# R's token mix made elementwise, one buffer for the first keys' exponentials, and TensorE in the last chunk's chain

### Which function is being tuned?

```python
xn = layernorm(x)                          # x: (32, 512, 256)
# attention, 16 heads of 16, causal, with rotary embedding
Q, K, V = (xn @ W.T + b for W, b in ((Wq, bq), (Wk, bk), (Wv, bv)))
Q, K = rope(Q), rope(K)
weights = softmax(where(causal, Q @ K.T / sqrt(16), -1e9))
attn = (weights @ V) @ Wo.T + bo
# feed-forward with a mix of each token and the one before
x_prev = concat([0, xn[:, :-1]])
xr = mu_r * xn + (1 - mu_r) * x_prev
xk = mu_k * xn + (1 - mu_k) * x_prev
r = sigmoid(einsum('btc,dc->btd', xr, W_r))
k = einsum('btc,dc->btd', xk, W_k)
ffn = r * einsum('btc,dc->btd', square(relu(k)), W_v)
out = x + attn + ffn
```

### What does the change do?

R no longer reads the tokens with two folded weights. ScalarE writes the transposed bank, shifted by one token and multiplied by (1 - mu_r), to a new tile `mix`; VectorE adds the bank multiplied by mu_r; the result is split into `mix_hi` and `mix_lo`, and R is three matmuls per tile and 128 features with the plain weight. K stays folded. The exponentials of the first 128 keys have one buffer instead of two. In the last batch's second chunk the reciprocals go by one DMA to 8 rows of `x_in`, a matmul with a 0/1 matrix spreads them to 128 partitions in PSUM, VectorE normalizes from there, and the product with Wo's second half is made in plain float32 from a reloaded Wo, without a split. The last group's four gathering DMAs are issued by ScalarE. The order table AT is new throughout, and other steps go to VectorE than before (`HELPED`).

```diff
-WEIGHTS = ("q", "k", "v", "f", "f_prev", "r", "r_prev", "c", "o")
+WEIGHTS = ("q", "k", "v", "f", "f_prev", "r", "c", "o")
...
 HELPED = {
+    "mix_lo": (0, 1, 3),
-    "center": (0, 1, 3, 4, 6, 7, 8, 12, 14, 15),
+    "center": (1, 3, 6, 7),
-    "mul_QB": (0, 1),
+    "mul_QB": (0,),
-    "mul_KB": (2,),
-    "normalize": (3, 7),
+    "mul_KB": (0,),
+    "normalize": (1, 2, 4),
-    "split_q_lo": (0,),
-    "split_k_lo": (0, 1, 2),
-    "ksq_lo": (0, 2),
+    "split_q_lo": (0, 1, 3),
+    "split_k_lo": (0, 1),
+    "ksq_lo": (0, 2, 3),
-    "attn_lo": (0, 2, 3, 5, 6, 7),
+    "attn_lo": (0, 1, 2),
...
-        p_first = [sb(f"p_first{i}", [P, GH, S]) for i in range(2)]
+        p_first = sb("p_first", [P, GH, S])
...
-        def p_of(group, kt):
-            return (p_first[group % 2], p_second, p_third, p_last)[kt]
+        p_of = (p_first, p_second, p_third, p_last)
...
+        def mixed_lo(eng, engine, n):
+            eng.wait_ge(mixed_high, n + 1)
+            engine.tensor_tensor(mix_lo[:, :, :], mix[:, :, :], mix_hi[:, :, :].bitcast(F32),
+                                 ALU.subtract).then_inc(mixed_low, 1)
...
+                elif name == "rows":
+                    sp.wait_ge(recip_done[1], B)
+                    sp.wait_ge(full["T0"], B)
+                    sp.wait_ge(full["T1"], B)
+                    sp.dma_start(x_in[0:SLOTS, 0:2, :].rearrange("h b (a t) -> h (b a) t", t=64), sums[1][:, :]).then_inc(rows_in, 16)
...
+            def last_tokens(bank, a0):
+                pe.wait_ge(free["B"], 1)
+                pe.wait_ge(o_in, 16)
+                for half in range(2):
+                    at = P * (a0 + half)
+                    last = nc.tensor.matmul(bank[:, D * half:D * half + D], rec[:, 1, at:at + P], last_o,
+                                            start=False, stop=half == 1)
+                return last
...
-                           "R0": (("r", 1), ("r_prev", 0)), "R1": (("r", 1), ("r_prev", 0)),
+                           "R0": (("r", 0),), "R1": (("r", 0),),
...
+                elif name == "B":
+                    pe.wait_ge(rows_in, 16)
+                    pe.wait_ge(spreads_step, 3)
+                    claim("B", k)
+                    nc.tensor.matmul(bank_of("B", k), spreads[:, :], x_in[0:SLOTS, 0:2, :].rearrange("h b t -> h (b t)"), start=True, stop=True).then_inc(full["B"], 1)
...
-                earlier = group - (2 if kt == 0 else 1)
-                if u in FIRST_UNIT and earlier >= 0:
-                    act.wait_ge(av_done, TT * earlier + kt + 1)
+                if u in FIRST_UNIT and group:
+                    act.wait_ge(av_done, TT * (group - 1) + kt + 1)
...
+                elif name in ("rest_T0", "rest_T1"):
+                    c = int(name[-1])
+                    act.wait_ge(full[name[-2:]], k + 1)
...
+                    nc.scalar.activation(mix[:, c, 1:S], bank_of(name[-2:], k)[:, 0:S - 1], ACT.Copy,
+                                         scale=rest_r[:, c:c + 1]).then_inc(weighted[c], 1)
+                elif name == "mix_hi":
...
+                    nc.scalar.activation(mix_hi[:, :, :], mix[:, :, :], ACT.Copy).then_inc(mixed_high, 1)
...
                 elif name in ("low_T0", "low_T1"):
                     c = int(name[-1])
                     dve.wait_ge(xn_hi[c], k + 1)
+                    dve.wait_ge(weighted[c], k + 1)
                     nc.vector.tensor_tensor(xa_lo[:, k % 2, c, 1:S + 1], bank_of(name[-2:], k),
-                                            xa_hi[:, k % 2, c, 1:S + 1].bitcast(F32), ALU.subtract).then_inc(free[name[-2:]], 1)
+                                            xa_hi[:, k % 2, c, 1:S + 1].bitcast(F32), ALU.subtract).then_inc(low_read[c], 1)
+                elif name in ("mix_T0", "mix_T1"):
+                    c = int(name[-1])
+                    dve.wait_ge(low_read[c], k + 1)
+                    bank, mu = bank_of(f"T{c}", k), mur_sb[:, c:c + 1]
+                    nc.vector.tensor_scalar(mix[:, c, 0:1], bank[:, 0:1], mu, None, ALU.mult)
+                    nc.vector.scalar_tensor_tensor(mix[:, c, 1:S], bank[:, 1:S], mu, mix[:, c, 1:S],
+                                                   ALU.mult, ALU.add).then_inc(free[f"T{c}"], 1)
...
+                elif name == "normalize_last":
...
+                    nc.vector.tensor_tensor(rec[:, 1, :], bank_of("B", 0), num[:, 1, :].bitcast(F32),
+                                            ALU.mult).then_inc(free["B"], 1)
```

More of the change, by code:

```diff
@@ new lines @@
+    "aggr": [22, 97, 178, 342],
+    "rstd": [24, 101, 180, 390],
+    "T0": [52, 127, 248, 701],
+    "T1": [50, 128, 235, 706],
+    "rope_add_q": [95, 179, 412, 869],
+    "rope_add_k": [140, 245, 637, 1022],
+    "split_q": [98, 184, 475, 883],
+    "split_q_lo": [119, 195, 508, 946],
+    "split_k": [145, 259, 661, 1048],
+    "split_k_lo": [149, 299, 709, 1075],
+    "read_V0": [142, 226, 634, 994],
+    "read_V1": [121, 173, 737, 950],
+    "read_K0": [94, 185, 532, 896],
+    "read_K1": [104, 191, 672, 1162],
@@ new lines @@
+    "square": [111, 201, 815, 1234],
+    "ksq_hi": [126, 262, 820, 1406],
+    "ksq_lo": [130, 272, 881, 1415],
+    "read_R0": [148, 302, 757, 1485],
+    "read_R1": [118, 269, 774, 1302],
+    "read_F0": [175, 506, 1080, 1493],
+    "read_F1": [170, 401, 1076, 1490],
+    "load_y": [18, 210, 1002, 1266],
+    "y_bias": [80, 525, 1112, 1481],
+    "y_gate": [218, 659, 1182, 1500],
+    "recip": [491, 627, 794, 976, 1151, 1280, 1430, 1487],
+    "spread": [495, 663, 801, 987, 1154, 1290, 1437],
@@ new lines @@
+    "spread_read": [553, 699, 821, 1030, 1184, 1339, 1461],
+    "rows": [1491],
+    "B": [1504],
+    "normalize_last": [1506],
+    "read_O0": [823, 1124, 1423, 1510],
+    "read_O1": [804, 1120, 1409, 1514],
+    "QA": [75, 156, 333, 816],
+    "QA+": [81, 161, 338, 822],
+    "QB": [56, 141, 326, 769],
+    "QB+": [78, 146, 329, 772],
+    "KA": [85, 181, 414, 875],
+    "KA+": [99, 194, 418, 884],
+    "KB": [63, 208, 597, 961],
+    "KB+": [73, 216, 601, 966],
+    "V0": [123, 196, 621, 983],
@@ new lines @@
+    "V0+": [131, 212, 626, 989],
+    "V1": [96, 158, 724, 937],
+    "V1+": [117, 168, 729, 942],
+    "K0": [88, 164, 522, 880],
+    "K0+": [91, 176, 527, 885],
+    "K1": [70, 171, 656, 1150],
+    "K1+": [93, 182, 664, 1155],
+    "R0": [113, 293, 734, 1477],
+    "R0+": [120, 298, 738, 1482],
+    "R1": [106, 253, 754, 1294],
+    "R1+": [110, 260, 758, 1296],
+    "F0": [147, 484, 1067, 1459],
+    "F0+": [152, 489, 1073, 1479],
+    "F1": [134, 392, 1061, 1456],
+    "F1+": [143, 397, 1069, 1474],
@@ new lines @@
+    "O0": [811, 1115, 1396, 1507],
+    "O0+": [819, 1119, 1407, 1508],
+    "O1": [789, 1110, 1394, 1509],
+    "O1+": [796, 1118, 1403, 1511],
+    "stats": [12, 14, 19, 21, 76, 82, 84, 86, 167, 172, 174, 177, 315, 332, 334, 337],
+    "center": [30, 35, 39, 41, 115, 124, 114, 116, 209, 214, 224, 227, 398, 421, 433, 551],
+    "load_x": [0, 0, 54, 57, 133, 139, 265, 273],
+    "sum": [420, 466, 559, 598, 740, 760, 893, 944, 1081, 1111, 1222, 1260, 1404, 1410, 1465, 1478],
+    "num": [423, 507, 603, 641, 825, 851, 924, 1006, 1126, 1158, 1297, 1316, 1418, 1447, 1470],
@@ new lines @@
+    "num_last": [1483],
+    "normalize": [662, 756, 889, 1065, 1272, 1373, 1476],
+    "attn_hi": [730, 761, 959, 1072, 1318, 1386, 1488],
+    "attn_lo": [765, 770, 1097, 1095, 1337, 1391, 1494],
+    "load_o": [1495],
+    "store": [844, 901, 1180, 1226, 1480, 1498, 1512, 1517],
+    "hi_T0": [53, 129, 255, 713],
+    "low_T0": [59, 137, 261, 716],
+    "hi_T1": [58, 138, 240, 715],
+    "low_T1": [72, 144, 247, 731],
+    "rest_T0": [55, 132, 251, 708],
+    "rest_T1": [64, 135, 242, 726],
@@ new lines @@
+    "mix_T0": [68, 155, 268, 725],
+    "mix_T1": [79, 162, 258, 735],
+    "mix_hi": [83, 169, 415, 799],
+    "mix_lo": [100, 183, 682, 892],
+    "load_q": [103, 107, 109, 112, 125, 136, 188, 193, 197, 199, 206, 213, 566, 628, 631, 660, 680, 686, 918, 940,
+        949, 957, 982, 995],
+    "load_k": [150, 153, 157, 159, 160, 163, 263, 279, 285, 331, 336, 341, 668, 671, 693, 705, 733, 736, 1060,
+        1064, 1068, 1071, 1091, 1096],
+    "max": [186, 187, 189, 190, 202, 203, 204, 220, 221, 228, 229, 230, 231, 233, 237, 238, 241, 266, 271, 277,
[9 rows of a table added]
@@ new lines @@
+    "turn": [192, 200, 207, 211, 215, 217, 219, 223, 225, 234, 236, 239, 243, 250, 254, 257, 264, 276, 281, 287,
[10 rows of a table added]
+    "high": [246, 321, 404, 471, 537, 610, 719, 793, 876, 962, 1037, 1138, 1195, 1271, 1335, 1397],
+    "low": [252, 324, 408, 478, 541, 614, 722, 800, 888, 970, 1044, 1146, 1203, 1276, 1345, 1400],
+    "exp_pe": [267, 270, 274, 278, 282, 286, 288, 303, 304, 305, 322, 344, 347, 348, 357, 361, 364, 370, 371, 374,
[9 rows of a table added]
+    "exp": [275, 280, 284, 289, 292, 295, 297, 308, 310, 314, 340, 351, 353, 356, 365, 368, 372, 376, 378, 384,
[9 rows of a table added]
@@ new lines @@
```

(132 more changed lines are left out.)

113 lines of the change are left out of this document (4 added, 109 removed), and 88 rows, old and new, of the table AT.

### What does the profiler show before the change?

How to read it: one execution, slowest core, us unless ns; L and a number is a source line. 1 busy time by engine, 2 the same in 40 slices (tenths; PEclk the granted TensorE clock), 3 DMA queues, 4 the chain that set the end, 5 groups by cost and what they waited for, 6 DMA issues and landing times.

```text
span 243.6 us, 5457 instructions; the slowest of 8 cores (242.3 to 243.6 us)
## 1 busy us (share of the span) xinstructions
PE 238.0 (98%) x1840; PEld 165.4 (68%) x1840; DVE 186.8 (77%) x660; ACT 160.3 (66%) x318; POOL 133.3 (55%) x140
## 2 busy tenths in 40 slices
PE   5999999999999999999999999999999999999989
PEld 2578989877767566566976766768676576564854
DVE  7777883798798898999686696989989999830322
ACT  7555758717776786876755877686837968896110
POOL 5201314799979691944306886797316383755530
DMA  5673979005965310455830002576951314013142
GB/s 141 204 165 116 257 203 192 1 0 126 213 149 135 84 28 2 125 127 155 190 98 2 10 21 75 152 192 175 187 154 31 106 35 137 5 30 85 36 129 89
DMA packets 20348, 26.58 MB, mean 109 GB/s; under 512 B 4320, under 2 KB 11104, under 8 KB 20320
## 3 DMA queue, kind: packets, MB, share of 16 engines
q1 hardware_dynamic: 20176, 26.22, 42.6%
q10 hardware_dynamic: 144, 0.01, 0.1%
HBM read 8.79 MB, written 2.36 MB: 46 GB/s over the span
## 4 chain that ended last, share of the span: by engine, by line
PE 79%; DVE 10%; SPq 5%; DMA 2%; issue 2%; POOL 1%; ACT 0%; POOLq 0%; DVEq 0%; ACTq 0%
PE ring_ps L616 17%; PE ring_ps L604 16%; PE av_ps L714 13%; PE ring_ps L698 10%; PE ring_ps L681 10%; DVE ring_ps L902 7%; PE av_ps L725 6%; PE ring_ps L629 4%; SPq L548 4%; DMA rec<-rscratch 2%; PE ring_ps L749 2%; PE ring_ps L741 1%; DVE mx L902 1%; SPq L556 1%; DMA rscratch<-sums 1%
## 5 line engine op out<-in xcount | busy, mean ns | idle before, releaser
L902 DVE CUSTOM_DVE_ANT_0 ring_ps<-ring_ps,causal 128x128 f32<-128x128 f32 (+3 forms) x256 | 117.7, 520 | 12.5 <-PE ring_ps L681 11.3
L681 PE MATMUL ring_ps<-k_stack,q_stack 62*128 62x256 f32 (+2 forms) x256 | 52.4, 354 | 0.7 <-issue 0.6
L698 PE MATMUL ring_ps<-q_stack,k_stack 64*128 64x256 f32 (+2 forms) x256 | 52.0, 355 | 0.3 <-DVE mx L902 0.3
L698 PEld LDWEIGHTS ring_ps<-q_stack,k_stack 64*128 64x128 f32 x256 | 32.0, 185 | 16.5 <-issue 7.1
L681 PEld LDWEIGHTS ring_ps<-k_stack,q_stack 62*128 62x128 f32 x256 | 32.0, 185 | 12.7 <-issue 4.5
L773 ACT ACTIVATE p_first<-ring_ps 128x512 f32<-128x512 f32 x64 | 34.4, 605 | 3.0 <-PE ring_ps L698 2.8
L902 DVE DVE_READ_ACCUMULATOR2_ANT mx<- 128x1 f32 x256 | 35.8, 140 | 0.0
L773 ACT ACTIVATE p_second<-ring_ps 128x384 f32<-128x384 f32 x64 | 27.9, 495 | 3.1 <-PE ring_ps L698 2.9
L725 PE MATMUL av_ps<-causal 128*128 128x512 bf16 x76 | 20.2, 420 | 2.5 <-POOL xa_lo L1005 2.5
L1024 POOL TENSOR_SCALAR_AFFINE_SELECT p_second<-p_second 128x512 f32<-128x512 f32 x16 | 10.4, 651 | 20.0 <-ACT p_second L773 20.0
L773 ACT ACTIVATE p_third<-ring_ps 128x512 f32<-128x512 f32 x32 | 18.2, 609 | 3.3 <-PE ring_ps L698 3.3
(11 more groups left out here) (154 smaller groups left out, 616.4 us busy)
## 6 DMA issues: line engine op xcount, KB each, us to landing
q_stack<-parts_q SPq DMA_DIRECT2D x24, 256.0 KB, 4.3
k_stack<-parts_k SPq DMA_DIRECT2D x24, 256.0 KB, 4.4
x_in<-in_x SPq DMA_DIRECT2D x8, 256.0 KB, 5.2
y<-in_x SPq DMA_DIRECT2D x4, 512.0 KB, 5.6
num<-av_sb SPq DMA_DIRECT2D x64, 32.0 KB, 2.0
rec<-rscratch SPq DMA_DIRECT2D x8, 256.0 KB, 3.9
out_x<-y SPq DMA_DIRECT2D x8, 256.0 KB, 2.8
trig_sb<-in_trig SPq DMA_DIRECT2D x1, 512.0 KB, 7.5
```

Of the source, the lines that this page charges most:

```text
L681: last = nc.tensor.matmul(bank[:, 2 * P * a:2 * P * a + keys], q_stack[n % 2][rows, slot, P * qt:P * qt + P], k_stack[n % 2][rows, slot, 0 ...
L698: last = nc.tensor.matmul(exp_view(group, u)[:, h, :], k_stack[n % 2][rows, slot, P * kt:P * kt + P], q_stack[n % 2][rows, slot, q0:S], st ...
L902: last = nc.vector.tensor_tensor_reduce(out=bank[:, col:col + keys], in0=bank[:, col:col + keys], in1=causal[:, S - keys:S], scale=1.0, sc ...
```

### What were the times without the change?

| | |
|---|---|
| time, median of 3 | 245.22 us |
| profiled execution, its own time | 245.33 us |
| span of the slowest core in it | 243.6 us |
| granted TensorE clock | 1.00 on all cores |
| PE busy | 238.0 us (98%), 1840 matmuls |
| PEld (weight load) busy | 165.4 us (68%) |
| DVE (VectorE) busy | 186.8 us (77%) |
| ACT (ScalarE) busy | 160.3 us (66%) |
| POOL (GpSimd) busy | 133.3 us (55%) |

### What was predicted before the run?

TensorE was taken to bound the kernel until about 215 us, a chain of transfers to set the end from 225 us. Sum: 245.2 - 10.7 (matmuls) + 2.5 (stalls) - 3 (tail) = 234.0 us, range 229.5 to 240.0.

### Did it help?

Slower: a run takes 1.1% more time than it did.

The kernel after takes 247.88 us (median of 4 runs, 247.61 to 248.84) against 245.12 us before (245.0 to 245.26): the ratio is 1.0113, 95% interval 1.0092 to 1.0134. It is slower by 2.8 us, where 234.0 us were forecast.

What follows compares the result with a forecast made beforehand.

Steps and rivals of the forecast that it cites:

- TensorE's saved work: Score loop: 96 of R's 192 matmuls go, 84 of them on the path at 0.127 us each, 10.7 us less.
- The single duration: R's matmuls: 0.127 us each, from 24 overlapping matmuls of this shape in 3.04 us.
- The elementwise work: R's mix: eight multiplies, eight mix steps, four high and low parts; VectorE gains about 5.5 us, ScalarE about 11.
- The term: Score loop: 2.5 us of stalls added, for banks held longer and the single buffer of first keys' exponentials.
- The tail: Kernel end: scratch write, spreading read and last splits go, a transfer and float32 matmul come; about 3 us less.
- The rival named in the prediction: Score loop: VectorE and ScalarE set the pace, saved matmuls become waits, near 248 us; slower was given 0.09.
- half a microsecond of buffer in most groups: Rival's term in the score loop: the single buffer of first keys' exponentials costs about half a microsecond in most groups.

### Why was the prediction wrong?

**The forecast took TensorE's saved work as saved time.** It read 29.9 of 30 us busy, said that TensorE bounds the kernel until 215 us, and counted 84 of the 96 removed matmuls of R at 0.127 us as 10.7 us off the path. This is the step that failed, and it is the main cause of the outcome. With those 96 matmuls left out of the kernel before and nothing else changed, the time stayed where it was: the ratio was 1.0014 (0.9986 to 1.0041). Even cores that kept the full clock won only 2.2 us (240.4 against 242.6 on average), not 10.7. The single duration was right; what was wrong is what stood beside it. The order of steps puts some of R's matmuls where TensorE would otherwise wait: behind the transposes of a batch, while ScalarE and VectorE read the banks, and ahead of the next scores. Around the last batch's transposes the 24 matmuls of before ran 2.84 us until the next scores; with 12 gone the scores came 2.6 us behind the transposes, held by the VectorE reading. On that core, at full clock throughout, the first maxima came 0.8 us earlier with 3.0 us of matmuls gone by then, and the last 2.0 us earlier with 10.7 us gone. That the transposes' wait swallows matmuls is shown; which waits took the rest stays open. A busy share of 99% said that something ran, not that the scores waited for it.

The Trainium skill, page "Trainium Kernel Development and Optimization", section "Best Practices", says to judge the distance to the roofline by MFU (the share of peak arithmetic) and the busy share of the weight loads, not by that of the matmuls. By that the trace agrees: before, the matmuls' share was 98% and the weight loads' 68%, and with 96 matmuls gone the matmul share still read 95%.

**The clock was no term of the sum.** Before, all cores ran at 2.4 GHz throughout. Every kernel here with fewer matmuls of R has cores whose clock falls to 1.2 GHz for a while (a mean of 0.993 over 242 us is 3.4 us at half speed), in the profiles each time after stretches in which TensorE idled: in the kernel after at about 58 and 66 us, after 1.6 idle us between 50 and 60 on the slowest core, on three cores at 211 us, and at 16 us on two. Fewer matmuls are not the only way there: the kernel before with one buffer for the first exponentials, all matmuls in place, had 8 of 32 core readings at 0.993. In the kernel with only the 96 matmuls removed, cores at a mean clock of 0.993 took 2.6 us longer than those at 1.000; in the kernel after it was 1.7 us, with only two core readings at full clock. Those cores are of different executions. Within one execution of the kernel with 96 matmuls less, the four cores that fell at 234 to 236 us took 20.8 to 21.0 us from the last copy of the sums of V to the end and the other four 19.0 to 19.4, so that fall cost 1.7 us on average. The time is that of the slowest of eight cores, so the fall counts whenever it hits one. On the two full-clock readings the kernel after took 241.8 us against 242.6: by these two it would be level or slightly ahead without the lower clock, not 11 us ahead. Ten dummy matmuls put into three of the kernel's waits left the time at 247.58 us against 247.88 and the clock below full on seven of eight cores, so how to hold the clock here stays open.

The Trainium skill, page "TensorE: Matmul & The Clock Gate", section "Part 1: The HAM clock gate (the "warmup" mystery)", says that the throttled state is the default and that activity releases it. The trace agrees in both levels and in what came before each fall. The same page, section "Terms", puts the penalty at the throttled time times the share of pulses lost. By that page a fall of 3.4 us to half is an estimated 1.7 us; the trace agrees, with 1.7 us on average within one execution, while between cores of different executions, at 1.000 and 0.993, the runs show 1.0 to 2.6 us.

**The elementwise work was sized right and placed wrong.** A VectorE pass over a bank lasted 0.74 us against 0.68 taken, a ScalarE high part 1.05 us against 1.05, and VectorE gained 6.8 us of work and ScalarE 9.0 us against 5.5 and 11. But the forecast set all stalls, the longer hold of the banks and the single buffer together at 2.5 us. Measured, the mix alone costs about 3.1 us (with it left out of the kernel after the ratio to before was 0.9985, with it 1.0113), and the single buffer 1.6 us (put alone into the kernel before it gave a ratio of 1.0066, with ScalarE now waiting 3.1 us for the product with V). The term was about half of these 4.7 us. The mix lengthens the very wait that R's matmuls used to cover: a bank is read four times instead of twice before it is free. Put straight behind those readings in the old order, with the single buffer, it made the kernel 265.73 us, and TensorE started no matmul for 3.8 us at one batch's transposes.

**The tail was right.** About 3 us less were forecast for the new tail, which has the reciprocals spread by a matmul instead of by a scratch write and a read. From the last copy of the sums of V to the end are 17.0 us after and 19.6 us before, 2.6 us less.

**The rival named in the prediction** put the other side at 248 us, since VectorE and ScalarE would set the pace. The time is right and the reason half right; its terms, 5.5 us of VectorE in full and half a microsecond of buffer in most groups, are not the 3.1 and 1.6 us measured, so the closeness is in part luck. With the maxima cut to 128 keys each, VectorE had 48 us less work and the kernel still took 243.0 us against 245.07. VectorE's load does not set the pace. VectorE's and ScalarE's latency does at the transposes, where a bank must be read before TensorE can go on; that the same holds at other places is argued, not shown.

**The sum as measured.** 245.1 us, + 0.3 for 96 matmuls less (the ratio 1.0014), + 3.1 for the mix, + 1.6 for the single buffer (1.0066), - 2.6 for the tail, gives 247.5 us, against 247.88. That leaves 0.4 us, about nothing, for the new order as a whole, although its head is slower: the first group's maxima are read at 59.0 us instead of 55.0, and still at 57.7 to 58.3 us with the mix left out. This share is worked out, not measured: the new order alone, with the old products, was not run. The terms come from different kernels and need not add so well.

### What carries over to other kernels?

Before counting removed work of the busiest engine as time, look at what that engine would do in its place: if the removed instructions stand between a producer's result and the moment it is read, they fill a wait, and removing them is worth only what they took beyond it. Work that is moved from TensorE to the engines that empty its banks comes back twice, as their time and as a longer hold of the bank; and here TensorE's clock fell after the idle time that this opened. In a program on eight cores take the slowest core, and split cores by granted clock before comparing, since means over mixed clocks hide both effects; cores of one execution are the cleanest pair.

### What was not expected of the hardware?

The granted clock is not the same on the eight cores of one execution, though they run one program on data of one kind: in the kernel with 96 matmuls less, four cores stayed at 1.000, three had 0.993 and one 0.986, with spans from 240.2 to 244.1 us. Two cores of it that idled alike (2.83 and 2.80 of 4 us busy, then 3.00 and 3.03) differed in what followed: a granted clock of 1.00 on one and 0.65 on the other in the next 4 us. And 48 us less work on VectorE, a quarter of its load, shortened the kernel by only 2.1 us.
